# VectorE copies a tile's first-layer weights by register, two indirect DMAs run at once, and the second FFN routes groups of 4, 5, 5 and 2 chunks

## The edit

VectorE copies w1 and b1 of a tile's expert to the slot, with the expert's number in a register, four tiles ahead of use. The bias b2 is read from the pack by register where the residual is formed. SyncE loads rows and stores pads only. Two indirect DMAs may be under way instead of three. The second FFN's groups are 4, 5, 5 and 2 chunks instead of 4, 4, 4 and 4. TensorE waits for the routing of a group to have read its logits before the next group's are written.

```diff
@@ -60,7 +60,7 @@
 
 
     groups = {(0, 0): (0, 2), (0, 1): (2, 4), (0, 2): (6, 6), (0, 3): (12, 4),
-              (1, 0): (0, 4), (1, 1): (4, 4), (1, 2): (8, 4), (1, 3): (12, 4)}
+              (1, 0): (0, 4), (1, 1): (4, 5), (1, 2): (9, 5), (1, 3): (14, 2)}
     phases = list(groups)
     phase_no = {k: i for i, k in enumerate(phases)}
     LAST = 3
@@ -92,9 +92,12 @@
     NOBODY = 1 << 20
 
     PACK = HID + HC + D
+    STAGED = HID + HC
     WEIGHT_SLOTS = 6
 
+
     AHEAD = 2
+    STAGES = 4
     DEEP = 4
     HIDDEN = 3
 
@@ -128,7 +131,6 @@
     def stream_bank(n):
         return n % 2 if stream[n][0] == "ffn0" else 0
 
-    UNDER_WAY = 3
 
     pool_order = []
     for f in range(2):
@@ -259,7 +261,7 @@
         tile_rows = sb("tile_rows", [P, RING, W])
         tile_no = tile_rows[:].bitcast(U32)[:, :, C_TOKEN:C_TOKEN + 1]
         y_rows = sb("y_rows", [P, RING, OUT_W])
-        stage_w = sb("stage_w", [P, WEIGHT_SLOTS, PACK])
+        stage_w = sb("stage_w", [P, WEIGHT_SLOTS, STAGED])
         x_stage = sb("x_stage", [P, DEEP, D])
         xT = sb("xT", [P, DEEP, P])
         hT = sb("hT", [P, HIDDEN, HC, P])
@@ -295,12 +297,12 @@
         logits_done, logits_taken = sem("logits_done"), sem("logits_taken")
         onehot_ready, ranks_done = sem("onehot_ready"), sem("ranks_done")
         routed, tabled = sem("routed"), sem("tabled")
-        landed = [sem(f"landed{s}") for s in range(UNDER_WAY)]
+        landed = [sem(f"landed{s}") for s in range(2)]
         pads_stored = sem("pads_stored")
         paused = sem("paused")
 
         rows_loaded = [sem(f"rows_loaded{q}") for q in range(QUADS)]
-        w_staged = [sem(f"w_staged{w}") for w in range(WEIGHT_SLOTS)]
+        w_staged = sem("w_staged")
         x_staged, xT_done, xT_copied = sem("x_staged"), sem("xT_done"), sem("xT_copied")
         h_done, relu_done = sem("h_done"), sem("relu_done")
         y_done, residual_ready, y_ready = sem("y_done"), sem("residual_ready"), sem("y_ready")
@@ -327,8 +329,9 @@
 
         def wait_landed(eng, q):
 
-            for m in range(max(q - UNDER_WAY + 1, 0), q + 1):
-                eng.wait_ge(landed[m % UNDER_WAY], 16 * (m // UNDER_WAY + 1))
+            for m in (q - 1, q):
+                if m >= 0:
+                    eng.wait_ge(landed[m % 2], 16 * (m // 2 + 1))
 
         def load4(eng, which, table, i, top):
 
@@ -353,7 +356,6 @@
             sp.wait_ge(fillers_made, 2)
             sp.dma_start(sorted_tiles[0], filler[:]).then_inc(fillers_stored, 16)
             sp.wait_ge(fillers_stored, 16)
-            sp.wait_ge(pack_loaded, 48)
 
             def load_rows(f, i, n):
 
@@ -367,19 +369,6 @@
                                  sorted_tiles[bass.ds(at[j], 1)].rearrange("n p w -> p n w")
                                  ).then_inc(rows_loaded[quad_of(f, i)], 16)
 
-            def stage_weights(f, i, n):
-                expert = load4(sp, ENGINE.SP, expert_of[f], i, E - 1)
-                for j in range(n):
-                    m = number(f, i + j)
-                    if m >= WEIGHT_SLOTS:
-                        freed = m - WEIGHT_SLOTS + 1
-                        sp.wait_ge(h_done, freed)
-                        sp.wait_ge(relu_done, freed)
-                        sp.wait_ge(residual_ready, freed)
-                    w = m % WEIGHT_SLOTS
-                    sp.dma_start(stage_w[:, w:w + 1, :],
-                                 w_pack[:, bass.ds(expert[j], 1), :]).then_inc(w_staged[w], 16)
-
             def store_pads(f):
 
                 sp.wait_ge(tabled, list_no[f, LAST] + 1)
@@ -393,19 +382,13 @@
                     lo, hi = spans[f, g]
                     quads = [(i, min(QUAD, hi - i)) for i in range(lo, hi, QUAD)]
                     sp.wait_ge(tabled, list_no[f, g] + 1)
-                    if g == 1:
-                        stage_weights(f, *quads[0])
                     wait_landed(sp, pool_no["rows", (f, g), groups[f, g][1] * R - 1])
                     if g == LAST:
                         sp.wait_ge(pads_stored, 16 * E * (f + 1))
-                    load_rows(f, *quads[0])
-                    for q in range(1, len(quads) + 1):
-                        if q < len(quads):
-                            load_rows(f, *quads[q])
-                        if q >= 2 or g > 1:
-                            stage_weights(f, *quads[q - 1])
-                        if g == LAST - 1 and q == len(quads):
-                            store_pads(f)
+                    for quad in quads:
+                        load_rows(f, *quad)
+                    if g == LAST - 1:
+                        store_pads(f)
                 if f == 0:
                     wait_landed(sp, pool_no["out", 0, WORK - 1])
                     for c in range(CHUNKS):
@@ -443,20 +426,20 @@
                     _, k, t = item
                     if t == 0:
                         pool.wait_ge(routed, phase_no[k] + 1)
-                    if q >= UNDER_WAY:
-                        pool.wait_ge(landed[q % UNDER_WAY], 16 * (q // UNDER_WAY))
+                    if q >= 2:
+                        pool.wait_ge(landed[q % 2], 16 * (q // 2))
                     pool.indirect_dma_start(
                         out=sorted_rows, out_offset=bass.IndirectOffsetOnAxis(ap=rows[k][:, t:t + 1], axis=0),
-                        in_=x_sb[:, groups[k][0] * R + t, :], in_offset=None).then_inc(landed[q % UNDER_WAY], 16)
+                        in_=x_sb[:, groups[k][0] * R + t, :], in_offset=None).then_inc(landed[q % 2], 16)
                 else:
                     _, f, i = item
                     s = ring(f, i)
                     pool.wait_ge(y_ready if f == 0 else y_summed, number(f, i) + 1)
-                    pool.wait_ge(landed[q % UNDER_WAY], 16 * (q // UNDER_WAY))
+                    pool.wait_ge(landed[q % 2], 16 * (q // 2))
                     pool.indirect_dma_start(
                         out=(x1, out)[f], out_offset=bass.IndirectOffsetOnAxis(ap=tile_no[:, s, :], axis=0),
                         in_=y_rows[:, s, 0:(OUT_W, D)[f]], in_offset=None, bounds_check=TOKENS - 1,
-                        oob_is_err=False).then_inc(landed[q % UNDER_WAY], 16)
+                        oob_is_err=False).then_inc(landed[q % 2], 16)
 
         @block.scalar
         def _(act):
@@ -773,6 +756,22 @@
                                             tile_rows[:, s, C_MEAN:C_MEAN + 1], tile_rows[:, s, C_RSTD:C_RSTD + 1],
                                             ALU.subtract, ALU.mult).then_inc(x_staged, 1)
 
+                listed = {spans[k][0]: list_no[k] for k in spans if k[0] == f}
+                expert = {}
+
+                def stage_weights(i):
+
+                    if i % QUAD == 0:
+                        if i in listed:
+                            dve.wait_ge(tabled, listed[i] + 1)
+                        for j, value in enumerate(load4(dve, ENGINE.DVE, expert_of[f], i, E - 1)):
+                            expert[i + j] = value
+                    n = number(f, i)
+                    if n >= WEIGHT_SLOTS:
+                        dve.wait_ge(relu_done, n + 1 - WEIGHT_SLOTS)
+                    nc.vector.tensor_copy(stage_w[:, n % WEIGHT_SLOTS, :],
+                                          w_pack[:, bass.ds(expert[i], 1), 0:STAGED]).then_inc(w_staged, 1)
+
                 def copy_xT(i):
                     n = number(f, i)
                     dve.wait_ge(xT_done, n + 1)
@@ -780,12 +779,10 @@
 
                 def add_residual(i):
                     n, s = number(f, i), ring(f, i)
-                    w = n % WEIGHT_SLOTS
-                    dve.wait_ge(w_staged[w], 16 * (n // WEIGHT_SLOTS + 1))
                     if n >= 3:
                         dve.wait_ge(y_summed, n - 2)
                     nc.vector.scalar_tensor_tensor(
-                        out=residual[:, n % 3, :], in0=stage_w[:, w, HID + HC:PACK], scalar=0.5,
+                        out=residual[:, n % 3, :], in0=w_pack[:, bass.ds(expert[i], 1), STAGED:PACK], scalar=0.5,
                         in1=tile_rows[:, s, 0:D], op0=ALU.mult, op1=ALU.add).then_inc(residual_ready, 1)
 
                 def take_output(i):
@@ -802,6 +799,8 @@
                     dve.wait_ge(y_summed, n + 1)
                     nc.vector.bn_stats(y_rows[:, s, D:OUT_W], y_rows[:, s, 0:D]).then_inc(y_ready, 1)
 
+                for i in range(STAGES):
+                    stage_weights(i)
                 for i in range(DEEP):
                     stage(i)
                 for i in range(AHEAD):
@@ -811,6 +810,8 @@
                         copy_xT(i + AHEAD)
                     if i + DEEP < WORK:
                         stage(i + DEEP)
+                    if i + STAGES < WORK:
+                        stage_weights(i + STAGES)
                     if i < WORK:
                         add_residual(i)
                     if i >= AHEAD:
@@ -930,6 +931,7 @@
             whole(pick((0, 3)))
             whole(place_rows((0, 3)))
```

(6 more changed lines are left out.)

## The computation

```python
x = x + 0.5 * ffn(layernorm(x))
x = x + attn(layernorm(x))       # 16 heads of 8 channels, segments of 256, every 4th token by head class
x = x + 0.5 * ffn(layernorm(x))

def ffn(xf):
    top1 = argmax(xf @ gate_w.T + gate_b)
    for e in range(8):
        y = relu(xf @ w1[e].T + b1[e]) @ w2[e].T + b2[e]
        out = out + where(top1 == e, y, 0)
```

## The kernel as it stood

| what | before |
|---|---|
| median of 3 runs | 542.76 us |
| the profiled execution, its span | 541.21 us, 539.4 us |
| TensorE matmul busy | 437.9 us (81%) |
| GpSimd busy | 356.3 us (66%) |
| VectorE busy | 321.6 us (60%) |
| ScalarE busy | 274.3 us (51%) |
| weight copies by DMA | 142 x 322.0 KB |
| row loads by DMA | 142 x 68.0 KB, 2.1 us to landing |

### Profiler output for the unedited kernel

The page is one execution under the profiler, slowest core; times in us unless marked ns, Lnnn a source line. Parts: engine busy times, 40 slices in busy tenths (PEclk is TensorE's granted clock), DMA queues, the critical chain, the costliest instruction groups (busy, mean ns, idle before and its releaser), DMA issues.

```text
span 539.4 us, 13538 instructions
## 1 busy us (share of the span) xinstructions
PE 437.9 (81%) x3914; PEld 414.0 (77%) x3914; DVE 321.6 (60%) x1229; ACT 274.3 (51%) x862; POOL 356.3 (66%) x557
## 2 busy tenths in 40 slices
PE   2999239799969999905778888788899999899990
PEld 1899239799968999904567667567799998799990
DVE  0648766356625666501688989987686753455540
ACT  0422006535643555503879888755465666266660
POOL 1058888888888787880000038576888888788885
PEclk9999999979997999965879797956699999799996
DMA  8962257477748786209200001031576785787720
GB/s 228 312 201 86 107 159 246 134 272 264 247 151 279 232 273 236 87 27 272 56 2 2 2 17 48 33 141 55 190 272 224 233 290 183 233 284 244 252 98 22
DMA packets 73191, 90.23 MB, mean 167 GB/s; under 512 B 11517, under 2 KB 49666, under 8 KB 72992
## 3 DMA queue, kind: packets, MB, share of 16 engines
q1 hardware_dynamic: 63760, 71.24, 40.3%
q0 software_dynamic: 8640, 17.52, 10.1%
q10 hardware_dynamic: 720, 0.60, 0.4%
HBM read 23.82 MB, written 19.62 MB: 81 GB/s over the span
## 4 chain that ended last, share of the span: by engine, by line
PE 47%; POOL 18%; DVE 12%; DMA 8%; issue 7%; ACT 4%; SPq 3%; POOLq 0%; ACTq 0%; DVEq 0%
PE classes L1051 16%; PE bank L1040 11%; POOL sorted_rows L448 7%; PE classes L1040 6%; POOL pause L441 5%; POOL x L456 3%; PE bank L1089 3%; DMA sorted_rows<-x_sb,rows 3%; POOL out_x L456 3%; PE bank L1030 2%; DVE row_max L865 2%; DVE probs L867 2%; PE bank L986 2%; ACT k_by_head L522 2%; PE bank L1124 1%
## 5 line engine op out<-in xcount | busy, mean ns | idle before, releaser
L448 POOL DMA_INDIRECT sorted_rows<-x_sb,rows x128 | 124.9, 976 | 139.7 <-DVE rows L700 112.9
L485 ACT ACTIVATE hT<-bank,stage_w 128x128 f32<-128x128 f32 x380 | 108.6, 369 | 104.0 <-PE bank L1040 101.8
L1051 PE MATMUL classes<-w_sb,hT 128*128 x1136 | 154.5, 281 | 0.0
L1051 PEld LDWEIGHTS classes<-w_sb,hT 128*128 128x128 f32 x1136 | 142.4, 197 | 0.6 <-issue 0.4
L1040 PE MATMUL bank<-xT,stage_w 128*128 128x128 f32 x760 | 105.3, 284 | 0.3 <-DVE xT L779 0.3
L1040 PEld LDWEIGHTS bank<-xT,stage_w 128*128 128x128 f32 x760 | 97.4, 201 | 0.7 <-issue 0.6
L441 POOL MEMSET pause<- 128x256 f32 x269 | 91.2, 339 | 0.1
L779 DVE COPY xT<-bank 128x128 f32<-128x128 f32 x142 | 41.0, 290 | 78.0 <-PE bank L1030 75.1
L456 POOL DMA_INDIRECT x<-y_rows,tile_rows x71 | 70.1, 988 | 20.5 <-issue 9.1
L456 POOL DMA_INDIRECT out_x<-y_rows,tile_rows x71 | 70.5, 993 | 17.8 <-issue 10.1
L485 ACT ACTIVATE hT<-classes,stage_w 128x128 f32<-128x128 f32 x188 | 53.8, 369 | 45.1 <-PE classes L1040 42.1
(11 more groups left out here) (115 smaller groups left out, 536.4 us busy)
## 6 DMA issues: line engine op xcount, KB each, us to landing
stage_w<-w_pack SPq DMA_DIRECT2D x142, 322.0 KB
tile_rows<-sorted_rows SPq DMA_DIRECT2D x142, 68.0 KB, 2.1
x_sb<-x SPq DMA_DIRECT2D x16, 268.0 KB, 5.4
x_sb<-in_x SPq DMA_DIRECT2D x16, 256.0 KB, 5.3
w_pack<-in_w SPq DMA_DIRECT2D x1, 2048.0 KB, 9.7
w_sb<-in_w SPq DMA_DIRECT2D x1, 2048.0 KB, 10.8
sorted_rows<-x_sb,rows POOLq DMA_INDIRECT x128
sorted_rows<-filler SPq DMA_DIRECT2D x17, 68.0 KB, 5.8
```

The source lines that it names most:

```text
L448: pool.indirect_dma_start(out=sorted_rows, out_offset=bass.IndirectOffsetOnAxis(ap=rows[k][:, t:t + 1], axis=0), in_=x_sb[:, groups[k][0] ...
L485: last = nc.scalar.activation(hT[:, n % HIDDEN, c, :], bank[n % HIDDEN][:, c * P:(c + 1) * P], ACT.Relu, bias=stage_w[:, n % WEIGHT_SLOTS, ...
L1051: last = nc.tensor.matmul(bank[4 + n % 2][:, 0:D], hT[:, n % HIDDEN, c, :], w2_sb[:, bass.ds(expert[i], 1), c, :], start=(c == 0), stop=(c ...
```

## Measured

The edit cost 7.4% of the run time.

The changed kernel takes 583.79 us (median of 10 runs, 578.07 to 590.95) against 541.78 us for the kernel before (10 runs): ratio 1.074, 95% interval 1.070 to 1.078. By the medians it is 42 us slower; three of its runs lie more than 1.5% above its fastest and are left out of the ratio, by which it is 40 us slower. The profiled execution has a span of 581.5 us.

What follows compares the result with a forecast made beforehand. GpSimd's stream of indirect DMAs was taken to set both FFN ends. First FFN: 6 us off waits; second: 384 + 99 x 1.475 + 2 + 3 = 535 us against 539.4; together about -10 us, so 533 us, range 522 to 547.

Steps and rivals of the forecast that it cites:

- that two under way would not slow GpSimd: Both expert FFNs: a quiet indirect DMA lands 2.13 us after its start, less than two pitches, 2.95 us.
- GpSimd's stream sets both ends: Both expert FFNs: GpSimd is busy almost without a break; TensorE ends some 13 us ahead in the first, 8 in the second.
- the DMA queues empty and TensorE's holes close: 142 copies of 322 KB leave queues 0.8 busy; TensorE's holes at 157 to 167 and 456 to 466 us should close.
- 6 us off GpSimd's waits in the first FFN: First FFN: of about 11 us of GpSimd waits on stores, 6 us were taken off.
- VectorE can carry the copy: Both expert FFNs: VectorE goes from 1.22 us to 2.0 us a tile, hidden under GpSimd's backlog.
- the 0.78 us allowed for: VectorE's copy: 128 to 256 columns adds 0.16 us, so 516 columns cost at most about 0.78 us.
- the rival that the prediction named on the slower side: VectorE at 2.4 us a tile delays TensorE's weights; second FFN ends about 555 us; slower by over 1%: 0.17.
- the groups: Second FFN: third group routed two steps later, 28 scatters left instead of 32, giving 535 us against 539.4 us.
- near 384 us: Second FFN: GpSimd starts the third group's scatters near 384 us instead of 374 us.
- 99 spacings of 1.475 us: Second FFN: GpSimd's indirect DMAs from the third group on, 28 scatters and 71 stores, one every 1.475 us.
- 3 us of waits: Second FFN: 3 us of GpSimd waits in the sum to 535 us.
- 2 us for the end: Second FFN: 2 us added in the sum to 535 us.

## Afterwards

### Why the prediction was wrong

It forecast 533 us, 10 us faster; the kernel takes 583.8 us against 541.8 us. The main cause is the depth: two indirect DMAs under way instead of three. With three under way again and all else of the change kept the kernel took 545.8 us, so the depth accounts for 38 of the 42 us (36 of 40 us by the ratios, 1.074 and 1.008). Weight copies and new groups together account for the other 4.

**The step that failed: that two under way would not slow GpSimd, because a quiet indirect DMA lands 2.13 us after its start, less than two spacings of 1.475 us.** The 2.13 us was read from the last store of the first FFN, and that store carried no rows; a store with rows takes about 3.0 us, as is worked out below. Expert lists are padded to 71 tiles, and a padded row's token lies outside the bound, so nothing is moved for it. The DMA view of the kernel before shows it, over 2.4 us from that store's start (40 slices of 60 ns: busy share in tenths, GB/s):

```profile
DMA  0011000000000000000000000001100000000000
GB/s 0 0 4 4 1 0 0 0 0 0 0 0 0 0 0 0 0 0 0 0 0 0 0 0 0 0 2 4 3 1 0 0 0 0 0 0 0 0 0 0
DMA packets 64, 0.00 MB, mean 0 GB/s; under 512 B 64, under 2 KB 64, under 8 KB 64
```

0.00 MB, for this store and the one before it (the first packets at the left are still those of the one before). Filled stores in the changed kernel look otherwise (247.5 to 252.3 us in slices of 120 ns; one store starts at the left edge, at 247.52 us, the next 1.47 us later):

```profile
DMA  4000000000000950000000000970000000000003
GB/s 143 0 0 0 0 0 0 0 0 0 0 0 0 393 179 0 0 0 0 0 0 0 0 0 0 322 250 0 0 0 0 0 0 0 0 0 0 0 0 109
```

The first one's rows move 1.55 to 1.8 us after its start (to 249.3 us), and the store two behind it, which waits for it, starts only at 250.67 us, 3.15 us after it. The empty packets end 1.8 us after the start too, but that store has landed at 2.1 us. So a filled store lands about 3.0 us after its start, estimated from the 3.15 us pair less the 0.17 us that stand before every store anyway, and that is longer than the 2.95 us that GpSimd needs for two. When the stores were emptied the spacing fell to 1.475 us; when the memset between them was cut the pair stayed at 3.15 us. Both show that the landing sets the pace of stores in the quiet stretch.

The Trainium skill, "DMA: Bandwidth & Descriptors", section "Anatomy of one DMA — SWDGE (gpsimd) path", says that most of a DMA's fixed cost is the write receipt, since the semaphore fires only once the last byte is confirmed in the target memory. This case agrees in that the wait follows the movement: 1.2 us from the end of movement to landing with rows (by the estimate above), 0.3 us from the last packet without. But counted from GpSimd's start the receipt is not the larger part of the 3.0 us here.

**How a tenth of a microsecond became 38 us.** Quiet pairs alone would be at most 142 x 0.10 = 14 us. Under load the price is higher: GpSimd's idle time before the 142 stores is 31.6 us with three under way and 55.6 us with two. The last store of the first FFN starts at 255.2 us with two under way and at 240.5 us with three (copies and new groups in both): 4.8 us of this arise in the 64 scatters (102.4 instead of 97.6 us from first to last) and 9.9 us from there to the last of the 71 stores (mean spacing 1.742 instead of 1.603 us). Attention starts behind the last landing and passes the 14.6 us on. In the second FFN the last scatter of the first three groups is 21.2 us late, the first of the last 57 stores 26.7 us, and those 57 add 11 us: 37.7 us at the last store.

**Right: GpSimd's stream sets both ends.** TensorE ends its last tile in the first FFN 5 us earlier than before and the FFN ends 15 us later.

**Right, but worth nothing: the DMA queues empty and TensorE's holes close.** With the copies alone (three under way, groups of four) TensorE runs 93 matmuls at 160 to 170 us where it ran 34, and the kernel took 543.2 us against 541.6 us. The forecast took 6 us off GpSimd's waits in the first FFN. The idle time before its 71 stores did fall by 6 us, from 20.5 to 14.6 us, but GpSimd's own operations grew beside VectorE's copies: the memset from 339 to 366 ns, the stores from about 990 to about 1020 ns. In the changed kernel every memset of 0.45 us or more overlaps such a copy. The spacing of stores in the first FFN went only from 1.605 to 1.591 us. The Trainium skill, "SBUF — State Buffer", section "SBUF: two separate sides", says that a VectorE copy from SBUF to SBUF in fp32 locks GpSimd out of the port pair that they share, descriptor writing included; the longer operations beside the copies agree with it, though no run here separates the lock from another cause.

**Right: VectorE can carry the copy.** It takes 0.52 us, not the 0.78 us allowed for; VectorE is busy 8.2 us in 10, some 1.5 us a tile, and TensorE keeps its 92 matmuls. So the rival that the prediction named on the slower side, VectorE at 2.4 us a tile with TensorE waiting for weights, did not occur; the cut in depth, which it held to be free, was the one that mattered.

**Forecast 4 us shorter, probably 3 us longer: the groups.** The forecast let GpSimd start the third group's scatters near 384 us, added 99 spacings of 1.475 us, 3 us of waits and 2 us for the end, and set the 535 us against the measured 539.4 us: a gain of 4 us. The start was right: with three under way and the new groups it was 383.8 us. But the same sum for groups of four, from the forecast's 374 us with 103 spacings, gives 531 us, where 539.4 us was measured. So the gain came from a sum that is some 8 us short, and by its own terms the new groups cost 4 us. Two terms were too small in both kernels: up to the last store's start, GpSimd took 7.8 us more than its spacings of 1.475 us before the change and 10.4 us more with the new groups and three under way, where the sum had 3 us, and from there to the end of the span it took 5.2 us, where the sum had 3.5 us. On the clock, with three under way, the kernel took 545.8 us with the new groups and 543.2 us with groups of four; with two under way 583.8 against 580.4 us. That is some 3 us each time, but the intervals overlap, so the sign is likely and not shown. TensorE's first tile of the second FFN came later too (389.8 against 382.1 us, of which 3.2 us were there when attention began), but the last store started only 4.6 us later.

**The change's parts do not add.** Two under way alone, with the weight copies still on the DMA queues, cost 66 us; with VectorE making the copies, about 38 us. With groups of four and two under way, moving the copies to VectorE took the kernel from 607.5 to 580.4 us, 27 us less; with three under way it gained nothing.

### What to carry to other kernels

A queue's depth has to cover the landing of the transfers that do the work: read the landing from the spacing at which a full transfer releases the next, and not from the last one in a stream without a look at the bytes that it moved, since it may be padding. A smaller depth turns delays of landings into waits of the engine that issues, so its price is set under load (38 us here) and not in the quiet stretch (14 us). And before counting closed holes of one engine as gain, ask which engine ends last: here, with the copies alone, TensorE ended 7 us earlier and GpSimd's last store started at 534.2 us as before.

### What the runs showed of the hardware

- An indirect store of 128 rows to DRAM lands about 3.0 us after GpSimd starts it (an estimate from the 3.15 us pair), an emptied one after 2.1 us, though in both the packets end 1.8 us after the start.
- Row scatters into the sorted list, another tensor in DRAM, kept 1.46 us between two in quiet stretches with two under way. With the short memset they came down to 1.27 us, 2.54 us for two, so such a scatter lands within about 2.4 us. Why the stores take longer was not tried; they also differ in checking a bound on the row numbers.
- A wait for a landing can stand in the profile as "issue", not as a DMA: 0.37 us before every second store with two under way (0.17 us with three or with emptied stores), and 0.75 us with the short memset.
- GpSimd's memset of 128 x 256 took 0.34 us alone and 0.51 us beside a VectorE copy of 128 x 516 (means 339 ns before the change, 366 ns with the copies).
